# Two-layer attention kernel: other places for the second layer's statistics on TensorE, a later centring of the q weights, and result banks released at the product

## What was changed

On TensorE the mean of job 1 moves from the middle to the end of token tile K1. In the last stage a tile Y0 to Y6 is cut into three chunks and one, instead of two and two, the variance of job 3 moves from behind Y4 into Y4 (before its last chunk), and the spreading of job 3's rows from the middle of Y6 to the end of Y5. A Y tile that takes over the bank of an earlier Y tile waits for that tile's product with the rows instead of for the addition behind it. On ScalarE the copy of job 2's rows moves from behind the four squares of job 3 to between the second and the third. On VectorE the q weights are centred (a mean and four subtractions) after all eight key shifts instead of ahead of them, and in the last stage result 2 comes before job 3's epsilon and result 3 before its diagonal.

```diff
--- before.py
+++ after.py
@@ -464,7 +464,7 @@
                 if n >= 4:
 
                     kind, j = MAIN[n - 4]
-                    pe.wait_ge(left[kind], j + 1)
+                    pe.wait_ge(scaled_ready if kind == "Y" else left[kind], j + 1)
                 return main_ps[MAIN_BANK[t]]
 
             def projection(j, chunks):
@@ -659,12 +659,12 @@
                 tokens_product("K", n, FIRST)
                 if n == 0:
                     variance(0)
-                elif n == 1:
-                    mean(1)
                 elif n == 4:
                     variance(1)
                 tokens_product("K", n, SECOND)
-                if n == 4:
+                if n == 1:
+                    mean(1)
+                elif n == 4:
                     rstd_to_rows(0)
                 elif n == 7:
                     rstd_to_rows(1)
@@ -699,18 +699,18 @@
                     mean(2)
                 attention_out(j, SECOND)
             for j in range(7):
-                ffn_out(j, FIRST)
-                if j == 6:
-                    rstd_to_rows(3)
-                ffn_out(j, SECOND)
+                ffn_out(j, early)
+                if j == 4:
+                    variance(3)
+                ffn_out(j, [CH - 1])
                 if j == 0:
                     variance(2)
                 elif j == 1:
                     mean(3)
                 elif j == 2:
                     rstd_to_rows(2)
-                elif j == 4:
-                    variance(3)
+                elif j == 5:
+                    rstd_to_rows(3)
             ffn_out(7, WHOLE)
 
         @block.scalar
@@ -810,8 +810,8 @@
                 act.wait_ge(left["H"], j + 1)
                 nc.scalar.activation(t_split[:, HI, o, cols(half)], tok[:, o, cols(half)], ACT.Copy).then_inc(t_hi, 1)
 
-            def square(job):
-                for c in range(CH):
+            def square(job, chunks=WHOLE):
+                for c in chunks:
                     act.wait_ge(centred, CH * job + c + 1)
                     nc.scalar.activation(centred_t[:, c, :], centred_t[:, c, :], ACT.Square).then_inc(squared, 1)
 
@@ -879,8 +879,9 @@
             square(2)
             for j in range(5, 8):
                 token2_hi(j)
-            square(3)
+            square(3, FIRST)
             copy_rows(2)
+            square(3, SECOND)
             copy_rows(3)
 
         @block.vector
@@ -1170,12 +1171,6 @@
             identity_times(k_max[:, :], 2).then_inc(k_diag_ready, 1)
             vals(0)
             vals(1)
-
-            dve.wait_ge(wq_summed, CH)
-            nc.vector.tensor_scalar(wq_mean[:, :], wq_sum[:, :], 1.0 / C, None, ALU.mult).then_inc(wq_averaged, 1)
-            dve.wait_ge(wq_averaged, 1)
-            for c in range(CH):
-                nc.vector.tensor_scalar(wq[:, c, :], wq[:, c, :], wq_mean[:, c:c + 1], None, ALU.subtract).then_inc(wq_centred, 1)
             vals(2)
             shift_keys(0)
             shift_keys(1)
@@ -1188,7 +1183,13 @@
             vals(5)
             shift_keys(6)
             shift_keys(7)
+
+            dve.wait_ge(wq_summed, CH)
+            nc.vector.tensor_scalar(wq_mean[:, :], wq_sum[:, :], 1.0 / C, None, ALU.mult).then_inc(wq_averaged, 1)
             vals(6)
+            dve.wait_ge(wq_averaged, 1)
+            for c in range(CH):
+                nc.vector.tensor_scalar(wq[:, c, :], wq[:, c, :], wq_mean[:, c:c + 1], None, ALU.subtract).then_inc(wq_centred, 1)
             vals(7)
 
             dve.wait_ge(ctx_made, SC)
@@ -1289,10 +1290,11 @@
             centre(3)
             result(0)
             result(1)
+            result(2)
             add_eps(3)
-            result(2)
+            result(3)
             rstd_diagonal(3)
-            for j in range(3, 8):
+            for j in range(4, 8):
                 result(j)
 
         @block.gpsimd
```

## What the kernel has to compute

```python
t = _to_tokens(x)                                  # (B, 1024, 512)
t = t + _L1_attn_ref(_ln_t(t), W_qkv, b_qkv, W_out, b_out)
t = t + _L1_ffn_ref(_ln_t(t), qidx, scales, W)
# _ln_t: (v - mean) / sqrt(var + 1e-5) over the 512 channels of a token
# _L1_attn_ref: k = softmax(k over the tokens); context = k^T v per head
#               out = (q @ context) @ W_out.T + b_out
# _L1_ffn_ref: y = x @ dequant_nf4(qidx, scales).T ; out = y @ W.T
```

## Baseline

| | before |
|---|---|
| median of 3 runs | 375.69 us (375.46 to 375.92) |
| profiled execution | 375.64 us |
| its span, slowest core | 373.8 us (cores: 371.8 to 373.8) |
| mean granted TensorE clock of that core | 0.999 |
| PE busy | 346.3 us, 93% |
| VectorE busy | 265.3 us, 71% |
| ScalarE busy | 174.0 us, 47% |
| GpSimd busy | 179.5 us, 48% |

### One profiled run, no edit

The page is one execution under the profiler, slowest core; times in us unless marked ns, Lnnn a source line. Parts: engine busy times, 40 slices in busy tenths (PEclk is TensorE's granted clock), DMA queues, the critical chain, the costliest instruction groups (busy, mean ns, idle before and its releaser), DMA issues.

```text
span 373.8 us, 5194 instructions; the slowest of 8 cores (371.8 to 373.8 us)
## 1 busy us (share of the span) xinstructions
PE 346.3 (93%) x1766; PEld 233.9 (63%) x1766; DVE 265.3 (71%) x403; ACT 174.0 (47%) x418; POOL 179.5 (48%) x299
## 2 busy tenths in 40 slices
PE   0988999999999999998999999999989999999985
PEld 0866665765554455544434567778877778878774
DVE  2598837555568787878798529789995275489776
ACT  1181655554776657654776734523333332123300
POOL 0132121343376777888765388958550500058430
PEclk9999999999999999999999999999999999999999
DMA  7953000003600000000621000600020000000023
GB/s 195 240 184 113 2 2 1 0 3 114 216 11 1 2 0 2 3 0 0 148 78 57 2 1 1 226 0 0 2 76 38 2 1 0 2 0 0 2 84 140
DMA packets 5209, 18.18 MB, mean 49 GB/s; under 512 B 960, under 2 KB 1472, under 8 KB 4288
## 3 DMA queue, kind: packets, MB, share of 16 engines
q1 hardware_dynamic: 5184, 17.86, 15.6%
HBM read 15.76 MB, written 2.10 MB: 48 GB/s over the span
## 4 chain that ended last, share of the span: by engine, by line
PE 47%; DVE 21%; POOL 11%; issue 10%; ACT 5%; DMA 3%; SPq 1%; DVEq 0%; POOLq 0%; ACTq 0%
PE fill L392 10%; PE pv_ps L392 9%; PE scores L392 8%; PE scores L444 7%; DVE neg_max L924 6%; PE pv_ps L457 5%; PE fill L457 4%; DMA raw_qk<-in_w_qk 3%; POOL total L1431 2%; POOL nf_line L1332 2%; POOL vs L1368 2%; DVE ke L1098 2%; POOL factor L1359 1%; DVE centred_t L1066 1%; DVE xn_scaled L1010 1%
## 5 line engine op out<-in xcount | busy, mean ns | idle before, releaser
L774 ACT ACTIVATE probs<-scores,neg_max 128x512 f32<-128x512 f32 x128 | 86.3, 685 | 60.2 <-DVE neg_max L924 60.1
L924 DVE TENSOR_REDUCE neg_max<-scores 128x2 f32<-128x1024 f32 x64 | 76.5, 1216 | 26.7 <-PE scores L444 26.6
L444 PE MATMUL scores<-qq,kk 64*128 64x512 f32 x384 | 54.0, 410 | 1.7 <-ACT probs L774 1.7
L444 PEld LDWEIGHTS scores<-qq,kk 64*128 64x128 f32 x384 | 33.3, 185 | 27.3 <-issue 13.0
L457 PE MATMUL fill<-probs,vs 128*64 128x512 f32 x128 | 30.6, 603 | 3.8 <-POOL vs L1368 3.6
L457 PE MATMUL pv_ps<-probs,vs 128*64 128x512 f32 x128 | 30.7, 604 | 2.3 <-POOL vs L1368 2.2
L392 PE MATMUL pv_ps<-xn,wqk 128*128 128x512 f32 x120 | 29.9, 397 | 1.8 <-DVE xn L1004 1.8
L1342 POOL TENSOR_TENSOR max_shift<-joint_max,neg_max 128x4 f32<-128x4 f32 x32 | 9.4, 295 | 45.7 <-DVE joint_max L931 45.7
L392 PEld LDWEIGHTS pv_ps<-xn,wqk 128*128 128x128 f32 x120 | 22.0, 188 | 8.7 <-issue 4.4
L1368 POOL TENSOR_TENSOR vs<-v_sb,factor 128x128 f32<-128x128 f32 x64 | 24.9, 410 | 2.6 <-POOL factor L1359 0.2
L774 ACT ACTIVATION_READ_ACCUMULATOR probs<-scores,neg_max 128x1 f32 x128 | 25.7, 201 | 0.0
(11 more groups left out here) (193 smaller groups left out, 666.1 us busy)
## 6 DMA issues: line engine op xcount, KB each, us to landing
x_in<-in_x SPq DMA_DIRECT2D x4, 512.0 KB, 7.8
raw_qk<-in_w_qk SPq DMA_DIRECT2D x4, 512.0 KB, 16.7
wkv_raw<-in_w_kv SPq DMA_DIRECT2D x1, 2048.0 KB, 9.0
x_res<-in_x SPq DMA_DIRECT2D x4, 512.0 KB, 7.9
out<-tok SPq DMA_DIRECT2D x7, 256.0 KB, 2.2
raw_v<-in_w_v SPq DMA_DIRECT2D x1, 1024.0 KB, 14.3
raw_p<-in_w_proj SPq DMA_DIRECT2D x1, 1024.0 KB, 6.6
nf_q<-in_qidx SPq DMA_DIRECT2D x1, 1024.0 KB, 5.6
```

The lines of the kernel that those rows point to most:

```text
L444: mm = pe.matmul(s_ps[half][:, cols(h)], kk[rows, pair % 2, a, s * P:(s + 1) * P], qq[rows, pair % 2, m, cols(half)], start=(n == 0), stop ...
L774: nc.scalar.activation(probs[at][:, h, cols(half)], s_ps[half][:, cols(h)], ACT.Exp, bias=neg_max[:, at, half, h:h + 1], accum_out=row_sum ...
L924: nc.vector.tensor_reduce(neg_max[:, k % DEEP, half, :], s_ps[half][:, :].rearrange("p (h n) -> p h n", h=2), AX_X, ALU.max, negate=True). ...
```

## Measured

The edit saved 0.73% of the run time.

The changed kernel takes 372.65 us (median of 4 runs, 372.46 to 373.27), the kernel before 375.62 us beside it (375.46 to 375.92): ratio 0.9927, 95% interval 0.9916 to 0.9939, 3.0 us less. The forecast was 372.7 us. The profiled execution has a span of 370.8 us on its slowest core, PE busy 344.4 us.

What follows compares the result with a forecast made beforehand. TensorE, all but saturated, sets the second layer's pace; only its three waits and the stretch after its last tile can go. 0.0 + 1.0 + 0.9 + 1.1 = 3.0 us, so 372.7 us, range 371.4 to 374.1.

Steps and rivals of the forecast that it cites:

- the later centring of the q weights: Second layer, first context product: TensorE's 1.02 us wait for the exponentials goes, centring falls into VectorE's slack; 1.0 us gained.
- the last stage up to TensorE's end: Last stage: Y4's 1.09 us wait for result 0 goes, job 3's variance may wait 0.2 us; 0.9 us gained.
- the tail behind TensorE: After TensorE's end: with job 3's rows some 2 us earlier, about 1.1 us of VectorE's 2.11 us goes.
- by about 1.8 us: Last stage, before Y4: early copy of rows and release at the product bring the awaited result 0 forward this much.
- The mean of job 1: TensorE's 0.90 us wait for GpSimd's total goes, but the transposes wait for a maximum some 0.4 us later; 0.0 us.
- What the forecast feared: Strongest opposing case: waits at job 3's variance, job 1's mean and the last context eat the gain; 376.5 us, slower 0.02.

## Afterwards

### Why the prediction was right

The kernel became 3.0 us faster, as forecast (372.7 us; measured 372.65). The main causes are two: the later centring of the q weights (1.0 us) and the new order of the last stage (1.86 us). A third part, the later mean of job 1, gave 0.1 us. The mechanisms that the forecast named were those that the runs show, but the agreement within 0.05 us is partly luck: its four terms 0.0, 1.0, 0.9 and 1.1 us measured 0.12, 1.02, 0.66 and 1.20, and their errors cancel.

- **Main cause 1, the later centring of the q weights: forecast 1.0 us, measured 1.0 us.** TensorE had waited 1.02 us at the first context product for an exponential, which waited for a key shift on VectorE, which stood behind 3.69 us of centring. Before the change the key shifts and exponentials that it waited for stood here:

```profile
277.77 1.27 DVE L1122 TENSOR_TENSOR ke<-ke,pv_ps 128x512 f32<-128x512 f32 x2
278.48 1.23 ACT L858 ACTIVATE ke<-ke 128x512 f32<-128x512 f32 x2 [5.31 <-DVE ke L1122]
```

After it the shifts start at 273.12 us, the wait is gone, and from the transposes to the context product it is 11.96 us instead of 12.98. With only the centring put back into the changed kernel, the wait returned (1.27 us) and the second layer was 1.37 us longer. The centring had slack at its new place: it ended at 288.14 us, before the last V tile's evacuation began at 289.85. Only part of the 3.69 us was VectorE's own work: some 2.0 us of it VectorE stood still while GpSimd ran its subtractions (below). That is more than the wait of 1.02 us, so it may have been enough to keep the two apart at the old place; no run tested this.
- **Main cause 2, the last stage up to TensorE's end: forecast 0.9 us, measured 0.66 us.** The stretch from the mean of job 3 to TensorE's end went from 20.77 to 20.11 us. The forecast step was: the wait of 1.09 us at tile Y4 goes, and at most 0.2 us returns at the variance inside Y4. The wait went, but 0.47 us came back; this is the term that was mis-sized. The rows before the change, Y3 and the last two sums of squares:

```profile
352.81 2.88 PE L392 MATMUL scores<-t_split,wf 128*128 128x512 f32 x12
...
354.90 2.98 POOL L1431 TENSOR_TENSOR total<-total,centred_t 128x512 f32<-128x512 f32 x2
```

Start to start, Y3 to Y4 took 3.97 us before (352.81 to 356.78) and 2.72 us after, so the wait cost 1.25 us, 0.16 more than its entry. In the changed kernel 9 matmuls of the 0.227 us that one takes (2.72 / 12) would end 2.04 us after the start of Y4, and the variance began 2.67 us after it, so its wait cost 0.63. The difference, 0.62 us, is the measured gain within 0.04. The new wait was larger than forecast for this reason: the sum of squares was ready 9.42 us after the mean of job 3 began (357.01 against 347.59), before the change 9.14 us (357.88 against 348.74), and with only the early copy of job 2's rows put back 9.14 us again. So 0.28 us of the 0.63 are the early copy's price. The copy did not hold up the squares: the third square ended at 353.23 us, and GpSimd began its next sum 0.14 us after the one before it in both kernels. But with the rows copied earlier VectorE's addition of result 0 (353.47 to 354.16) was running when GpSimd's next sum began, and that sum took 1.57 us instead of 1.28.
- **Main cause 2, the tail behind TensorE: forecast 1.1 us, measured 1.20 us.** VectorE had ended 2.11 us behind TensorE, because results 4 to 7 need the rows of job 3, whose copy began here before the change:

```profile
365.32 0.60 ACT L820 ACTIVATE rstd_rows<-pv_ps 128x512 f32<-128x512 f32 x1 [10.26 <-PE pv_ps L547]
```

Counted from the mean of job 3, this copy began at 16.58 us before and at 14.56 us after, 2.0 us earlier, as forecast. VectorE now ends 0.91 us behind TensorE, which is the last half result's 0.42 and 0.42 us and the signal to it. With only the places of job 3's steps put back, TensorE ended 0.68 us earlier and the kernel 0.50 us later. So TensorE paid 0.68 us for 1.20 us at the end.
- **The two parts of main cause 2 overlap.** From the mean of job 3 to VectorE's end it is 22.88 us before the change. It is 21.54 with the early copy and the release at the product but the old places of job 3's steps (1.34 us less), 21.70 with the new places but neither copy nor release (1.18 less), and 21.02 with all (1.86 less, where the two single gains would add up to 2.52).
- **What removed the wait at Y4 was said too loosely.** The forecast named both the early copy of the rows and the release at the product, "by about 1.8 us"; together they released Y4's bank 2.1 us earlier (5.85 against 7.99 us after the mean of job 3), where 1.25 was enough. They are largely the same gain made twice: with the release alone put back nothing was lost (138.22 against 138.24 us over the second layer), with the copy alone put back 0.23 us, with both 0.68 us.
- **The mean of job 1: forecast 0.0 us, measured 0.1.** This is the step in which counting waits would have misled. TensorE waited 0.90 us for GpSimd's total, and that wait is gone. But VectorE's run of centring and keys begins with this mean and ends with the maximum that the transposes need, and TensorE had arrived there only 0.4 us after it. Now it waits 0.85 us there. The forecast had that maximum 0.4 us later; it came 0.2 us later (ending at 266.09 instead of 265.89), which leaves the 0.1 us. With the mean put back, the first wait returned (0.88 us), the second vanished, and the second layer changed by 0.08 us.

What the forecast feared, that the variance of job 3 and the mean of job 1 would each make TensorE wait 1 us or more and the later centring would hold up the last context product, did not come: there was no wait at the last context product and none at the mean, and the variance waited 0.47 us.

The Trainium skill, Perfetto Trace Analysis, section Optimization Strategy, advises to find the gaps of the busiest engine and to make what they wait for start sooner. For two of TensorE's three gaps here (1.02 us at the context product, 1.09 us at Y4) that was worth 1.0 and 0.66 us. The third, the mean's 0.90 us, was closed too and yielded 0.1 us, since the next meeting with VectorE was as close.

### What to carry to other kernels

Before a wait on the leading engine is counted as a gain, go on to the next place where that engine meets the one that the moved step starts, and compare arrivals there: 0.90 us were worth 0.1 us here, because that next margin was 0.4 us. At the end of this kernel it was not the leading engine's end that counted but the chain of the last results: it paid to let TensorE lose 0.7 us to get the last statistics out earlier, by 0.5 us net. Where two edits serve one wait, take each back alone and both together, since either may already be enough. And when a step moves in time, look at what the other engines run beside it: here one move took VectorE's subtractions out from beside GpSimd's (2.0 us less), and another put an addition in front of a GpSimd sum (0.28 us more).

### What the runs showed of the hardware

The four subtractions on the q weights (128x512, type f32) took 3.69 us on VectorE while GpSimd ran its own subtractions of the same shape (5.32 us for four), before the change and again with the centring put back; at the new place, with GpSimd idle, they took 1.66 us. So the move took away 2 us of VectorE's work besides its order. The four were not slowed alike. Read one by one, before the change:

```profile
273.39 1.29 POOL L1468 TENSOR_TENSOR wlora<-nf_w,wlora 128x512 fp32r<-128x512 f32 x1
273.50 1.47 DVE L1178 TENSOR_SCALAR wq<-wq,wq_mean 128x512 f32<-128x512 f32 x1
274.64 1.47 POOL L1468 TENSOR_TENSOR wlora<-nf_w,wlora 128x512 fp32r<-128x512 f32 x1
274.89 1.51 DVE L1178 TENSOR_SCALAR wq<-wq,wq_mean 128x512 f32<-128x512 f32 x1
276.32 0.48 DVE L1178 TENSOR_SCALAR wq<-wq,wq_mean 128x512 f32<-128x512 f32 x1
276.71 0.48 DVE L1178 TENSOR_SCALAR wq<-wq,wq_mean 128x512 f32<-128x512 f32 x1
```

The first two began while a GpSimd subtraction was running and each ended 0.28 us after that subtraction's end; the last two ran behind GpSimd's work and took 0.48 us each, as at the new place. The Trainium skill, SBUF — State Buffer, section SBUF: two separate sides, says that VectorE and GpSimd share a pair of SBUF ports as an exclusive lock, for VectorE instructions in a two-port mode or (against a GpSimd instruction that reads SBUF) with two inputs in SBUF, and that whoever starts first holds it for its whole instruction. The trace agrees in that each slow subtraction lasted until GpSimd's own instruction was over; that the subtractions run in such a mode no row shows. The additions of results, which read both inputs from SBUF, behave in the same way: before and after the change the four that took 0.91 to 1.06 us ended 0.55 us after the GpSimd sum beside them, against 0.69 us for one not held up. It holds the other way round as well: a GpSimd sum of 1.28 us took 1.55 to 1.57 us where VectorE's addition was running at its start. VectorE's products with the rows, with one input in PSUM, took 0.68 to 0.69 us beside the same sums.

A wait that is listed ahead of a matmul was smaller than what it cost by about 0.16 us: 1.09 us listed and 1.25 us from start to start at Y4 before the change, 0.47 and 0.63 us at the variance after it. A matmul that waits for nothing starts before the listed end of the one ahead (12 matmuls are listed with 2.88 us, and the next one begins 2.72 us after the first of them). The Trainium skill, Perfetto Trace Analysis, section Tensor Engine Instruction, says that this end is an estimate from the size of the instruction; the rows agree with that.
